# A two-layer decoder on eight cores: the first cross attention's scores in row tiles of 32, one head at a time

## The chip, the cores and the metric

One Trainium2 chip, eight cores; each core computes one batch row of the same program, with no exchange between them. The metric is device time in microseconds of the slowest core. Engines: TensorE (PE) multiplies, VectorE (DVE), ScalarE (ACT) and GpSimd (POOL) do element work, SyncE (SP) issues most of the DMAs.

## The reference

x is 8 x 100 x 256, the context 8 x 361 x 192, all float32, 16 heads of 16. The two layers are, cut to what matters:

```python
x = x + attn0(layernorm(x))                      # self attention, no bias, no mask
x = x + xattn0(layernorm(x), ctx, mask)          # cross attention: the stage that is changed
x = x + ffn0(layernorm(x))                       # shared expert + 16 routed experts
x = x + attn1(layernorm(x))                      # causal, biases, output projection
x = x + xattn1(layernorm(x), ctx)                # one head of 256
x = x + ffn1(layernorm(x))                       # 8 experts, top 2

def xattn0(x, context, mask):
    q = (x @ Wq), k = (context @ Wk), v = (context @ Wv)      # 16 heads of 16
    scores = einsum('bhid,bhjd->bhij', q, k) * 16 ** -0.5     # 100 x 361 for each head
    scores = where(mask, scores, -max)
    return (softmax(scores) @ v) @ Wo
```

## The kernel before

The program is one block for each engine, written by hand in the order in which each engine runs it; semaphores (`x0.*` for this stage) order the engines among each other. Nothing is moved by a scheduler: what stands first in an engine's queue and waits holds all that stands behind it.

Products that need more accuracy than one pass on rounded operands (type fp32r) are split: a rounded part ("h") and the remainder ("l"). q x k is then qh x kh + qh x kl + ql x kh. Other products run in float32, two records of PE to a matmul.

The first cross attention (`x0`), by its parts:

- Keys. `x0_keys` (L1130) gives 128 x 362 for each half of the heads (8 heads of 16 rows: KD = 2 halves). ACT rounds them to kTh (`rounded_keys`, L488), DVE takes the remainder kTl (`rest_of_keys`, L680). POOL copies kTh into the stack kS (`stack_rounded`, L372), and DVE puts 64 rows of kTl over one half of each copy (`stack_rests`, L758), so that a stack of 128 rows holds 64 rows of kh and 64 of kl.
- Queries. After the second layer norm (its reciprocal deviation `rstd` is POOL's, L343) PE projects four groups of four heads (`turned_product`, L1020); the weights wq0 come with each group's 64 columns twice. ACT rounds (L507), DVE takes remainders (L766). The queries are then staged with a mask for each head, so that a matmul over 128 rows sees one head only: qmh and qml, for the first group by DVE (`stage_queries`, L773 and L779), for the other three by POOL (L388).
- Scores (`x0_scores`, L1177 and L1178). Two matmuls of 128 rows x 362 columns for each head: qmh against the stack (qh x kh + qh x kl), qml against kTh (ql x kh). Four PSUM banks, so PE runs four heads ahead.
- Softmax. DVE adds the mask and takes the row's minimum (`x0_min`, L788; the scores are negated), ACT does the exponential and the row's sum (`x0_exp`, L513). PE transposes the 100 x 361 probabilities in three pieces (`x0_turn`, L1194), ACT or, for heads 3, 7, 11, 13 and 15, DVE copies them out (L520, L799).
- Values (`x0_values`, L1217): for a group of four heads, 12 matmuls into 32-row strips of one PSUM bank.
- Reciprocals of the sums: DVE's `x0_reciprocal` for four heads (L793, 100 x 4); `x0_turn_reciprocal` (L1206) makes from them, in four matmuls with 32 columns each, 128 x 100 in the layout of the values; DVE copies it (L810) and multiplies (`x0_output`, L806). `x0_project` (L1225) multiplies by Wo, and DVE adds to x (L840, `x_done`).

PE's order is: projections, four heads' scores, then for each h the scores of head h + 4 and the transposes of head h, with a group's reciprocals at h % 4 == 1 and its values at h % 4 == 3.

While this runs, ACT (L449) and POOL (L357, L359) round the weights of the first feed-forward and take their remainders. The weights of the last feed-forward go to memory that this stage uses; SP waits for `x_done` to reach 2, which is this stage's end, and then issues them (L301). `keep_warm` (L1000) issues matmuls on a tile of zeros whose result nobody reads.

The first self attention already multiplies in row tiles of 32: `scores` (L1054) slices queries and keys at rows 32 i to 32 i + 32, a tile holding two heads, with the keys spread by a mask called parity (L692).

Of the kernel before, what the change touches and what calls it, by code (L numbers as in the profile page):

```python
# [27 lines left out]
T, D = 100, 256  # L28
# [39 lines left out]
BY_DVE = (3, 7, 11, 13, 15)  # L68


def decoder(nc, x_in, ctx_in, mask_in, ident_in, hmask_in, causal_in,
# [8 lines left out]
    with stack:  # L80
# [76 lines left out]
        qTh, qTl = (at("scratch", n, [128, GROUPS, T], F32R) for n in ("qTh", "qTl"))  # L157
# [30 lines left out]
        kS = at("early", "kS", [128, GROUPS, SE], F32R)  # L188
        place["early"] = ROUND0
        wqkv0 = at("early", "wqkv0", [128, KD, 3 * D])  # L190
        wq0 = at("early", "wq0", [128, KD, 2 * D])
        wkv0 = at("early", "wkv0", [CK, 2, 2 * D])
        wo0 = at("early", "wo0", [128, GROUPS, D])
        qmh, qml = (at("early", n, [128, H, T], F32R) for n in ("qmh", "qml"))
# [25 lines left out]
        x0 = sems("x0", "k_mm kh kl stacked q_mm qh ql staged_dve staged_pool v_mm v_evac s_mm ttr exp rec tr_mm pt_evac pt_evac_dve stacked_pool r_mm r_evac pv_mm o_evac wo_mm mbias")  # L220
# [22 lines left out]
        BY_POOL = [(0, 3), (0, 4), (0, 5), (1, 0), (1, 1), (1, 2)]  # L243
# [14 lines left out]
        TWICE = slice(HPK, HPK + HG)  # L258
        QUERY_BANKS = (6, 7, 4, 5)
# [24 lines left out]
        def _(sp):  # L284
# [7 lines left out]
            for dst, src in ((wq0, wq0_in), (wo0, wo0_in)):  # L292
                sp.dma_start(dst[:], src).then_inc(ld.x0, 16)
# [43 lines left out]
        def _(pool):  # L337
# [32 lines left out]
            def stack_rounded(m):  # L370
                pool.wait_ge(x0.kh, m + 1)
                pool.tensor_copy(kS[:, 2 * m:2 * m + 2, :], kTh[:, m, :].bitcast(F32).unsqueeze(1).broadcast_to([128, 2, SE])) \  # L372
                    .then_inc(x0.stacked_pool, 1)

            stack_rounded(0)
# [7 lines left out]
            stack_rounded(1)  # L383

            for g in range(1, GROUPS):
                for dst, src, ready, heads in ((qmh, qTh, x0.qh, TWICE), (qml, qTl, x0.ql, slice(HG * (g % 2), HG * (g % 2) + HG))):
                    pool.wait_ge(ready, g + 1)
                    pool.tensor_tensor(dst[:, HG * g:HG * g + HG, :], src[:, g, :].bitcast(F32).unsqueeze(1).broadcast_to([128, HG, T]),  # L388
                                       hmask[:, heads].unsqueeze(2).broadcast_to([128, HG, T]), ALU.mult).then_inc(x0.staged_pool, 1)
# [35 lines left out]
        def _(act):  # L425
# [79 lines left out]
            for g in range(GROUPS):  # L505
                act.wait_ge(x0.q_mm, g + 1)
                act.activation(qTh[:, g, :], ps[:, QUERY_BANKS[g], 0:T], ACT.Copy, scale=-QSCALE).then_inc(x0.qh, 1)  # L507
            context_values(1)
            round_weights(0, 3)

            def x0_exp(h):
                act.wait_ge(x0.ttr, h + 1)
                act.activation(pX[:, h % RING, 0:S], pX[:, h % RING, 0:S], ACT.Exp, scale=-1.0, bias=mx[:, h:h + 1],  # L513
                               accum_out=sm[:, h:h + 1]).then_inc(x0.exp, 1)
# [7 lines left out]
            x0_exp(0)  # L522
            x0_exp(1)
# [112 lines left out]
        def _(dve):  # L636
# [117 lines left out]
            def stack_rests(m):  # L754
                dve.wait_ge(x0.kl, m + 1)
                dve.wait_ge(x0.stacked_pool, m + 1)
                for g, dst, rows in ((2 * m, slice(64, 128), slice(0, 64)), (2 * m + 1, slice(0, 64), slice(64, 128))):
                    dve.tensor_copy(kS[dst, g, :], kTl[rows, m, :].bitcast(F32)).then_inc(x0.stacked, 1)  # L758

            layer_norm(1)  # L760
            rest_of_keys(1)
            stack_rests(0)

            def rest_of_queries(g):
                dve.wait_ge(x0.qh, g + 1)
                dve.scalar_tensor_tensor(qTl[:, g, :], ps[:, QUERY_BANKS[g], 0:T], -QSCALE, qTh[:, g, :].bitcast(F32),  # L766
                                         ALU.mult, ALU.subtract).then_inc(x0.ql, 1)

            def stage_queries():

                queries = ps[:, QUERY_BANKS[0], 0:T]
                dve.wait_ge(x0.qh, 1)
                dve.scalar_tensor_tensor(qmh[:, 0:HG, :], queries.unsqueeze(1).broadcast_to([128, HG, T]), -QSCALE,  # L773
                                         hmask[:, TWICE].unsqueeze(2).broadcast_to([128, HG, T]), ALU.mult, ALU.mult) \
                    .then_inc(x0.staged_dve, 1)
                rest_of_queries(0)
                dve.wait_ge(x0.ql, 1)
                for i in range(2):
                    dve.tensor_tensor(qml[:, 2 * i:2 * i + 2, :], qTl[:, 0, :].bitcast(F32).unsqueeze(1).broadcast_to([128, 2, T]),  # L779
                                      hmask[:, 2 * i:2 * i + 2].unsqueeze(2).broadcast_to([128, 2, T]), ALU.mult) \  # L780
                        .then_inc(x0.staged_dve, 1)
# [682 lines left out]
```

## Time and profile before

| what | value |
|---|---|
| median of 3 runs | 149.65 us (148.81 to 152.13) |
| the profiled execution's own time | 149.0 us |
| its span, slowest core (core 7) | 147.1 us |
| spans of the eight cores | 145.4 to 147.1 us |
| granted TensorE clock | 1.00, on core 6 0.997 |
| HBM read | 26.82 MB |

The span goes from the first to the last instruction of a core; the execution's own time also holds what lies around it. The profile is that of core 7. Its chain of waits follows the work that ended last back from the end; its timelines give start, length, engine, line, output and inputs, and in brackets how long the engine had been idle and what ended that. A PE matmul's length in a timeline holds its passage through the array, so the distance between starts tells its cost, and that is what the chain's lengths show.

### The profile page before, as it was taken

How to read it: one execution, taken by the hardware profiler on the slowest of the kernel's cores; microseconds unless marked ns; L12 is line 12 of the kernel's file. 1: busy time of each engine (PE TensorE's matmuls, PEld its weight loads, DVE VectorE, ACT ScalarE, POOL GpSimd, SP SyncE). 2: the span in 40 equal slices, each digit the busy share in tenths (PEclk: the TensorE clock that was granted, in tenths of full speed). 3: DMA queues.
4: the chain of work that ended last, by engine and by line, in shares of the span. 5: the costliest groups of instructions: out<-in, count | busy, mean ns of one | idle time of the engine just before them, and what ended most of it. 6: DMA issues, size and time to landing. Idle time of an engine off the chain costs nothing.

```text
span 147.1 us, 2797 instructions; the slowest of 8 cores (145.4 to 147.1 us)
## 1 busy us (share of the span) xinstructions
PE 136.2 (93%) x977; PEld 107.7 (73%) x977; DVE 83.8 (57%) x230; ACT 94.0 (64%) x199; POOL 112.0 (76%) x106
## 2 busy tenths in 40 slices
PE   6799999879999997999999879999999999999992
PEld 2377868557765765957666344989999989999991
DVE  0578488987635547475912625354255796795241
ACT  3126336989996759983844869643369797794320
POOL 1400255999999999999995592999987999999900
PEclk9999999999999999999999999999999999999999
DMA  3839998997002999999800000003899999800000
GB/s 67 227 94 339 322 351 264 260 404 267 9 7 73 324 315 305 330 347 334 331 0 0 0 4 0 0 0 94 303 343 327 306 314 331 336 9 0 4 0 28
DMA packets 6509, 27.10 MB, mean 184 GB/s; under 512 B 1612, under 2 KB 3072, under 8 KB 4576
## 3 DMA queue, kind: packets, MB, share of 16 engines
q1 hardware_dynamic: 5936, 26.34, 54.5%
q10 hardware_dynamic: 560, 0.59, 1.5%
q8 instruction: 8, 0.13, 0.4%
q14 instruction: 5, 0.04, 0.1%
HBM read 26.82 MB, written 0.10 MB: 183 GB/s over the span
## 4 chain that ended last, share of the span: by engine, by line
PE 72%; DMA 10%; ACT 7%; DVE 5%; issue 2%; SPq 1%; POOL 0%; DVEq 0%; ACTq 0%
PE ps L1272 11%; PE ps L1273 11%; PE ps L1274 11%; DMA w_raw<-ffn_in 7%; PE ps L1020 4%; DMA wqkv<-wqkv_in 4%; PE ps L1300 4%; PE ps L1070 3%; PE ps L1194 3%; PE ps L1062 2%; ACT w_rounded L449 2%; PE ps L1054 2%; PE ps L1130 2%; PE ps L1217 2%; ACT pX L513 2%
## 5 line engine op out<-in xcount | busy, mean ns | idle before, releaser
L359 POOL TENSOR_TENSOR w_rest<-w_raw,w_rounded 128x704 fp32r<-128x704 f32 (+2 forms) x58 | 93.3, 1643 | 2.1 <-ACT w_rounded L449 1.6
L449 ACT ACTIVATE w_rounded<-w_raw 128x704 fp32r<-128x704 f32 (+2 forms) x60 | 42.4, 751 | 6.8 <-DMA w_raw<-ffn_in 6.8
L1272 PE MATMUL ps<-w_rounded,xh 128*100 128x352 f32 (+1 forms) x72 | 24.2, 336 | 0.6 <-POOL w_rest L359 0.6
L1273 PE MATMUL ps<-w_rest,xh 128*100 128x352 f32 (+1 forms) x72 | 24.0, 333 | 0.0
L1274 PE MATMUL ps<-w_rounded,xl 128*100 128x352 f32 (+1 forms) x72 | 23.9, 332 | 0.0
L1272 PE MATMUL ps<-w_rounded,hiddenTh 128*100 128x256 f32 x56 | 16.9, 302 | 0.0
L675 DVE TENSOR_TENSOR w_rest<-w_raw,w_rounded 128x704 fp32r<-128x704 f32 x8 | 12.4, 1546 | 6.8 <-ACT w_rounded L449 6.8
L1273 PE MATMUL ps<-w_rest,hiddenTh 128*100 128x256 f32 x56 | 15.8, 281 | 0.0
L936 DVE SCALAR_TENSOR_TENSOR hidden<-sg,comb,ps 100x352 f32<-100x352 f32 x16 | 9.1, 575 | 11.5 <-PE ps L1274 10.2
L1274 PE MATMUL ps<-w_rounded,hiddenTl 128*100 128x256 f32 x56 | 15.7, 280 | 0.0
L539 ACT ACTIVATE sg<-ps,rstd 100x352 f32<-100x352 f32 (+1 forms) x17 | 9.3, 554 | 6.5 <-PE ps L1274 6.5
L1272 PEld LDWEIGHTS ps<-w_rounded,xh 128*100 128x100 f32 x72 | 11.8, 164 | 1.5 <-POOL w_rest L359 1.0
L1274 PEld LDWEIGHTS ps<-w_rounded,xl 128*100 128x100 f32 x72 | 11.9, 165 | 0.7
L1273 PEld LDWEIGHTS ps<-w_rest,xh 128*100 128x100 f32 x72 | 11.8, 165 | 0.5
L343 POOL TENSOR_TENSOR rstd<-veps,mhalf 100x1 f32<-100x1 f32 x6 | 3.3, 555 | 11.0 <-DVE veps L657 8.3
L549 ACT ACTIVATE hiddenTh<-ps 128x300 fp32r<-128x300 f32 (+2 forms) x19 | 7.8, 411 | 5.5 <-PE ps L1300 5.5
L946 DVE TENSOR_TENSOR hiddenTl<-ps,hiddenTh 128x300 fp32r<-128x300 f32 (+2 forms) x19 | 8.7, 460 | 3.2 <-ACT hiddenTh L549 2.8
L1000 PE MATMUL ps<-idle 128*128 128x512 bf16 x28 | 9.0, 441 | 1.2 <-DVE idle L746 1.2
L513 ACT ACTIVATE pX<-pX,mx 100x361 f32<-100x361 f32 x16 | 9.4, 592 | 0.7 <-DVE mx L788 0.7
L1272 PEld LDWEIGHTS ps<-w_rounded,hiddenTh 128*100 128x100 f32 x56 | 9.2, 164 | 0.7 <-DVE hiddenTl L946 0.4
L1273 PEld LDWEIGHTS ps<-w_rest,hiddenTh 128*100 128x100 f32 x56 | 9.3, 166 | 0.0
L1274 PEld LDWEIGHTS ps<-w_rounded,hiddenTl 128*100 128x100 f32 x56 | 9.2, 165 | 0.0
(192 smaller groups left out, 259.2 us busy)
## 6 DMA issues: line engine op xcount, KB each, us to landing
w_raw<-ffn_in SPq DMA_DIRECT2D x12, 1088.0 KB, 8.6
w_raw<-ffn_in SPq DMA_DIRECT2D x3, 1536.0 KB, 16.6
w_raw<-ffn_in SPq DMA_DIRECT2D x4, 960.0 KB, 7.1
wqkv<-wqkv_in SPq DMA_DIRECT2D x1, 768.0 KB
wqkv<-wqkv_in ACTq DMA_DIRECT2D x2, 256.0 KB, 5.5
wq<-wq_in SPq DMA_DIRECT2D x1, 512.0 KB
wo<-wo_in SPq DMA_DIRECT2D x1, 512.0 KB
wkv<-wkv_in SPq DMA_DIRECT2D x2, 192.0 KB, 5.1
```

Of the source, the lines that this page charges most:

```text
L359: pool.tensor_tensor(rest[f][s][:, cols], raw[f][s][:, cols], rounded[f][s][:, cols].bitcast(F32), ALU.subtract).then_inc(weights[f].rest_ ...
L449: act.activation(rounded[f][s][:, cols], raw[f][s][:, cols], ACT.Copy).then_inc(weights[f].rounded, 1)
L513: act.activation(pX[:, h % RING, 0:S], pX[:, h % RING, 0:S], ACT.Exp, scale=-1.0, bias=mx[:, h:h + 1], accum_out=sm[:, h:h + 1]).then_inc( ...
L539: act.activation(gate if f == 0 and c > 0 else sg[c % len(sg)][:, 0:F.W], gate, ACT.Silu, scale=rstd[:, 0:1]).then_inc(q.silu, 1)
L549: act.activation(hiddenTh[c % 2][:, 0:n, :], ps[:, turned_bank(f, c), 0:n * T], ACT.Copy).then_inc(q.hT, 1)
L675: dve.tensor_tensor(rest[1][s][:, cols], raw[1][s][:, cols], rounded[1][s][:, cols].bitcast(F32), ALU.subtract) \
L936: dve.scalar_tensor_tensor(h, sg[c % len(sg)][:, 0:F.W], comb[:, e:e + 1], up, ALU.mult, ALU.mult) \
L946: dve.tensor_tensor(hiddenTl[c % 2][:, 0:n, :], ps[:, turned_bank(f, c), 0:n * T].rearrange("p (b t) -> p b t", b=n), hiddenTh[c % 2][:, 0 ...
L1000: pe.matmul(ps[:, bank, :], idle[:, 0:128], idle[:], start=True, stop=True)
L1272: pe.matmul(out, lh, rh, start=start, stop=False)
L1273: pe.matmul(out, lh, rl, start=False, stop=False)
L1274: return pe.matmul(out, ll, rh, start=False, stop=stop)
```

## The change

Scores are computed in row tiles of 32 as in the first self attention. A tile of 32 rows holds two heads; `spread_keys` on POOL writes kTh and kTl once with the even head's rows and once with the odd head's (kmh, kml, by parity), for each half two multiplies of 128 x 724 in place of one cast. The stack kS and the staged queries qmh and qml go. Each head's scores are three matmuls of 32 rows x 362 columns: qh x kmh, qh x kml, ql x kmh. The heads are taken in the order 0, 2, 1, 3 within a group (`ORDER`), so that neighbours lie in different tiles.

The queries are projected in two halves of 128 rows, without repeated columns: the first where the four groups stood, the second behind the first four heads' scores, followed by two idle matmuls. ACT rounds the second half between its first and second exponential, DVE takes its remainder behind its second minimum. The DMA of wq0 takes each group's 64 columns once, in pieces of 64.

The reciprocal is taken of each sum repeated 32 times (100 x 128, rinvW), and one transpose for each group takes the place of four matmuls. Two more pieces of the first feed-forward's weights are rounded by POOL instead of ACT.

```diff
+ORDER = [HG * g + j for g in range(GROUPS) for j in (0, 2, 1, 3)]
...
-        BY_POOL = [(0, 3), (0, 4), (0, 5), (1, 0), (1, 1), (1, 2)]
+        BY_POOL = [(0, 1), (0, 2), (0, 3), (0, 4), (0, 5), (1, 0), (1, 1), (1, 2)]
...
-        QUERY_BANKS = (6, 7, 4, 5)
+        QUERY_BANKS = (6, 7)
...
-            for dst, src in ((wq0, wq0_in), (wo0, wo0_in)):
-                sp.dma_start(dst[:], src).then_inc(ld.x0, 16)
+            once = wq0_in.rearrange("p k (g twice c) -> p k g twice c", g=GROUPS, twice=2)[:, :, :, 0, :]
+            sp.dma_start(wq0[:].rearrange("p k (g c) -> p k g c", g=GROUPS), once).then_inc(ld.x0, 16)
+            sp.dma_start(wo0[:], wo0_in).then_inc(ld.x0, 16)
...
-            stack_rounded(0)
+            def spread_keys(m):
+                for dst, src, ready in ((kmh, kTh, x0.kh), (kml, kTl, x0.kl)):
+                    pool.wait_ge(ready, m + 1)
+                    pool.tensor_tensor(dst[:, m], src[:, m, :].bitcast(F32).unsqueeze(1).broadcast_to([128, 2, SE]),
+                                       parity[:].unsqueeze(2).broadcast_to([128, 2, SE]), ALU.mult).then_inc(x0.spread, 1)
+
+            pool.wait_ge(scaled.parity, 1)
+            spread_keys(0)
             inverse_deviation(1)
...
-            stack_rounded(1)
-
-            for g in range(1, GROUPS):
-                for dst, src, ready, heads in ((qmh, qTh, x0.qh, TWICE), (qml, qTl, x0.ql, slice(HG * (g % 2), HG * (g % 2) + HG))):
...
+            spread_keys(1)
             rests(0, own[0][:9])
...
             context_values(1)
-            round_weights(0, 3)
+            round_weights(0, 1)
...
             x0_exp(0)
+            rounded_queries(1)
             x0_exp(1)
...
-                dve.reciprocal(rinv[:, HG * g:HG * g + HG], sm[:, HG * g:HG * g + HG]).then_inc(x0.rec, 1)
+                dve.reciprocal(rinvW[:, g, :].rearrange("t (h c) -> t h c", h=HG),
+                               sm[:, HG * g:HG * g + HG].unsqueeze(2).broadcast_to([T, HG, 2 * HD])).then_inc(x0.rec, 1)
...
-            stage_queries()
+            rest_of_queries(0)
...
             for h in range(AHEAD):
-                if h + 1 < GROUPS:
-                    rest_of_queries(h + 1)
                 x0_min(h)
-            stack_rests(1)
+                if h == 1:
+                    rest_of_queries(1)
...
-                pe.matmul(bank, qmh[:, h, :], kS[:, h // HG, :], start=True, stop=False)
-                pe.matmul(bank, qml[:, h, :], kTh[:, m, :], start=False, stop=True).then_inc(x0.s_mm, 1)
+                for p in (h,):
+                    tile, odd = ORDER[p] % HPK // 2, ORDER[p] % 2
+                    rows = slice(32 * tile, 32 * tile + 32)
+                    for q, k, q_ready, spread in ((qTh, kmh, x0.qh, 2 * m + 1), (qTh, kml, x0.qh, 2 * m + 2), (qTl, kmh, x0.ql, 2 * m + 2)):
+                        pe.wait_ge(q_ready, m + 1)
+                        pe.wait_ge(x0.spread, spread)
+                        last = pe.matmul(ps[0:T, p % BANKS, 0:SE], q[rows, m, :], k[rows, m, odd, :], start=k is kmh and q is qTh,
+                                         stop=q is qTl)
+                    last.then_inc(x0.s_mm, 1)
...
-                for j in range(HG):
-                    h = HG * g + j
-                    last = pe.matmul(ps[32 * j:32 * j + 32, 6 + g % 2, 0:T], rinv[:, h:h + 1].broadcast_to([T, 32]),
-                                     ident[0:T, 0:T], start=True, stop=True, skip_group_check=True)
-                last.then_inc(x0.r_mm, 1)
+                pe.transpose(ps[:, 6 + g % 2, 0:T], rinvW[:, g, :], ident[0:T, 0:T]).then_inc(x0.r_mm, 1)
...
             for h in range(BANKS):
                 x0_scores(h)
+            x0_queries(1)
+            keep_warm(2, 5)
             for h in range(H):
```

On PE, inside the loop, from the transposes of head 5 on (L1194) with the reciprocals of the first group (L1206, rinv) and the scores of heads 10 and 11, before:

```order
L1194 MATMUL ps<-ident,pX 128x100 x3
L1206 MATMUL ps<-ident,rinv 32x100 x4
L1177 MATMUL ps<-kS,qmh 100x362
L1178 MATMUL ps<-kTh,qml 100x362
L1194 MATMUL ps<-ident,pX 128x100 x3
L1177 MATMUL ps<-kS,qmh 100x362
L1178 MATMUL ps<-kTh,qml 100x362
L1194 MATMUL ps<-ident,pX 128x100 x3
L1217 MATMUL ps<-pXT,vS 32x100 x12
```

and the same place in the change (transposes L1170, scores L1154, reciprocals L1180, values L1190):

```order
L1170 MATMUL ps<-ident,pX 128x100 x3
L1180 MATMUL ps<-ident,rinvW 128x100
L1154 MATMUL ps<-kmh,qTh 100x362
L1154 MATMUL ps<-kml,qTh 100x362
L1154 MATMUL ps<-kmh,qTl 100x362
L1170 MATMUL ps<-ident,pX 128x100 x3
L1154 MATMUL ps<-kmh,qTh 100x362
L1154 MATMUL ps<-kml,qTh 100x362
L1154 MATMUL ps<-kmh,qTl 100x362
L1170 MATMUL ps<-ident,pX 128x100 x3
L1190 MATMUL ps<-pXT,vS 32x100 x12
```

Every head's scores are one matmul more and stand between two heads' transposes as before; the reciprocals are one matmul instead of four.

On POOL, around the rstd of the second layer norm (L343, in the change L344), before:

```order
L372 CAST kS<-kTh 128x724
L343 TENSOR_TENSOR rstd<-veps,mhalf 100x1
L378 TENSOR_SCALAR mbias<-mask 100x361
L381 CAST identR<-ident 100x100
L382 CAST causalR<-causal 100x400
L372 CAST kS<-kTh 128x724
L388 TENSOR_TENSOR qmh<-qTh,hmask 128x400
```

and in the change (the weights' remainders are w_rest):

```order
L374 TENSOR_TENSOR kmh<-kTh,parity 128x724
L374 TENSOR_TENSOR kml<-kTl,parity 128x724
L344 TENSOR_TENSOR rstd<-veps,mhalf 100x1
L381 TENSOR_SCALAR mbias<-mask 100x361
L384 CAST identR<-ident 100x100
L385 CAST causalR<-causal 100x400
L374 TENSOR_TENSOR kmh<-kTh,parity 128x724
L374 TENSOR_TENSOR kml<-kTl,parity 128x724
L360 TENSOR_TENSOR w_rest_73<-w_raw_70,w_rounded_76 128x512
```

Two multiplies stand ahead of rstd instead of one cast, the second of which waits for DVE's remainder of the keys; the six staged query parts behind are gone.

## Rows read from the trace of the kernel before

**Rows 1.** The page, its first part: busy us, share, instructions of each engine.
```profile
PE 136.2 (93%) x977; PEld 107.7 (73%) x977; DVE 83.8 (57%) x230; ACT 94.0 (64%) x199; POOL 112.0 (76%) x106
```

**Rows 2.** Chain of waits, first cross attention and its end: start us, us, what.
```profile
21.99 1.99 PE ps L1020 x16
23.98 0.47 PE ps L1150 x2
...
32.38 0.31 PE ps L1206 x8
32.69 0.34 PE ps L1177
...
33.20 0.26 PE ps L1194 x3
33.46 0.17 PE ps L1177
...
34.10 0.72 PE ps L1217 x24
...
38.61 0.67 PE ps L1194 x6
...
44.14 0.43 DVE x L840
...
44.98 9.64 DMA w_raw<-ffn_in
```

**Rows 3.** Windows: length, busy us (instructions) of PE, PEld, DVE, ACT, POOL; PEclk, DMA, GB/s.
```profile
27.04:38.60 11.56, 10.47 (x123) 7.74 (x123) 10.08 (x38) 10.66 (x36) 11.32 (x12) 1.00 0.76 272
38.60:44.59 5.99, 5.96 (x90) 3.95 (x88) 2.54 (x10) 5.41 (x13) 5.75 (x8) 1.00 0.01 4
```

**Rows 4.** Timeline of DVE: start us, us, what (idle before it, and its releaser).
```profile
27.53 1.94 DVE L758 CAST kS<-kTl 64x362 fp32r<-64x362 f32 x2
```

**Rows 5.** Timeline of PE, first heads of the cross attention.
```profile
24.68 0.38 PE L1177 MATMUL ps<-kS,qmh 128*100 128x362 f32 x1 [0.24 <-DVE qml L779]
24.89 0.33 PE L1178 MATMUL ps<-kTh,qml 128*100 128x362 f32 x1
...
26.22 0.33 PE L1178 MATMUL ps<-kTh,qml 128*100 128x362 f32 x1
27.04 0.39 PE L1194 MATMUL ps<-ident,pX 100*128 100x100 f32 x2 [0.49 <-DVE mx L788]
```

**Rows 6.** Chain of waits, self attentions: 32-row tiles (L1054), transposes (L1062), idle matmuls (L1000).
```profile
8.64 0.71 PE ps L1054 x7
...
10.84 0.51 PE ps L1054 x4
11.36 0.48 PE ps L1062 x4
...
14.36 0.35 PE ps L1062 x4
...
64.85 0.43 PE ps L1000 x2
```

**Rows 7.** Groups of instructions by form: count, busy us, mean ns, idle before.
```profile
L359 POOL TENSOR_TENSOR w_rest<-w_raw,w_rounded 128x512 fp32r<-128x512 f32 x22 | 28.6, 1317 | 0.5
...
L388 POOL TENSOR_TENSOR qmh<-qTh,hmask 128x400 fp32r<-128x400 f32 x3 | 2.6, 853 | 0.8 <-ACT qTh L507 0.8
...
L793 DVE RECIPROCAL rinv<-sm 100x4 f32<-100x4 f32 x4 | 0.7, 168 | 0.0
...
L733 DVE TENSOR_TENSOR ps<-ps,rinv 100x128 f32<-100x128 f32 x2 | 0.6, 300 | 0.1
...
L881 DVE RECIPROCAL ps<-ps 100x16 f32<-100x16 f32 x1 | 0.3, 267 | 0.0
```

**Rows 8.** Timeline of POOL around the second layer norm.
```profile
17.36 0.79 POOL L372 CAST kS<-kTh 128x724 fp32r<-128x724 f32 x1 [9.62 <-ACT kTh L488]
19.97 0.56 POOL L343 TENSOR_TENSOR rstd<-veps,mhalf 100x1 f32<-100x1 f32 x1 [1.82 <-DVE veps L657]
```

More of the change, by code:

```diff
@@ L156, in decoder @@
         rinvT = at("scratch", "rinvT", [128, GROUPS, T])
-        qTh, qTl = (at("scratch", n, [128, GROUPS, T], F32R) for n in ("qTh", "qTl"))
+        qTh, qTl = (at("scratch", n, [128, KD, T], F32R) for n in ("qTh", "qTl"))
+        rinvW = at("scratch", "rinvW", [T, GROUPS, 128])
+        scratch_end = max(scratch_end, place["scratch"])
         place["scratch"] = SCRATCH
@@ L187, in decoder @@
         place["early"] = ROUND0
-        kS = at("early", "kS", [128, GROUPS, SE], F32R)
-        place["early"] = ROUND0
         wqkv0 = at("early", "wqkv0", [128, KD, 3 * D])
-        wq0 = at("early", "wq0", [128, KD, 2 * D])
+        wq0 = at("early", "wq0", [128, KD, D])
         wkv0 = at("early", "wkv0", [CK, 2, 2 * D])
         wo0 = at("early", "wo0", [128, GROUPS, D])
-        qmh, qml = (at("early", n, [128, H, T], F32R) for n in ("qmh", "qml"))
+        kmh, kml = (at("early", n, [128, KD, 2, SE], F32R) for n in ("kmh", "kml"))
         kTh, kTl = (at("early", n, [128, KD, SE], F32R) for n in ("kTh", "kTl"))
@@ L219, in decoder @@
         att = [sems("a0", att_names), sems("a1", att_names + "bias aT_mm aT_evac wo_mm")]
-        x0 = sems("x0", "k_mm kh kl stacked q_mm qh ql staged_dve staged_pool v_mm v_evac s_mm ttr exp rec tr_mm pt_evac pt_evac_dve stacked_pool r_mm r_evac pv_mm o_evac wo_mm mbias")
+        x0 = sems("x0", "k_mm kh kl spread q_mm qh ql v_mm v_evac s_mm ttr exp rec tr_mm pt_evac pt_evac_dve r_mm r_evac pv_mm o_evac wo_mm mbias")
         x1 = sems("x1", "k_mm k_evac m_mm m_evac v_mm v_evac s_mm mx exp rec tr_mm pt_evac pv_mm")
@@ L504, in _, with rounded_queries @@
             turned_x(1)
-            for g in range(GROUPS):
-                act.wait_ge(x0.q_mm, g + 1)
-                act.activation(qTh[:, g, :], ps[:, QUERY_BANKS[g], 0:T], ACT.Copy, scale=-QSCALE).then_inc(x0.qh, 1)
+            def rounded_queries(m):
+                act.wait_ge(x0.q_mm, m + 1)
+                act.activation(qTh[:, m, :], ps[:, QUERY_BANKS[m], 0:T], ACT.Copy, scale=-QSCALE).then_inc(x0.qh, 1)
+            rounded_queries(0)
             context_values(1)
-            round_weights(0, 3)
+            round_weights(0, 1)
             def x0_exp(h):
@@ L513, in x0_exp @@
                 act.activation(pX[:, h % RING, 0:S], pX[:, h % RING, 0:S], ACT.Exp, scale=-1.0, bias=mx[:, h:h + 1],
-                               accum_out=sm[:, h:h + 1]).then_inc(x0.exp, 1)
+                               accum_out=sm[:, ORDER[h]:ORDER[h] + 1]).then_inc(x0.exp, 1)
             def x0_evac(h):
@@ L751, in _, with rest_of_queries @@
             self_attention(0)
[L754 to L758, printed above, removed]
             layer_norm(1)
             rest_of_keys(1)
[L762 to L766, printed above, removed]
+            def rest_of_queries(m):
+                dve.wait_ge(x0.qh, m + 1)
+                dve.scalar_tensor_tensor(qTl[:, m, :], ps[:, QUERY_BANKS[m], 0:T], -QSCALE, qTh[:, m, :].bitcast(F32),
                                          ALU.mult, ALU.subtract).then_inc(x0.ql, 1)
[L769 to L781, printed above, removed]
             def x0_min(h):
@@ L1154, in _, with x0_queries @@
             turned_x(1)
-            for g in range(GROUPS):
-                if g == 2:
-                    pe.wait_ge(x0.v_evac, 1)
-                turned_product(QUERY_BANKS[g], wq0, 128 * g).then_inc(x0.q_mm, 1)
+            def x0_queries(m):
+                turned_product(QUERY_BANKS[m], wq0, 128 * m).then_inc(x0.q_mm, 1)
+            x0_queries(0)
             x0_middle_values(1).then_inc(x0.v_mm, 1)
@@ L1190, in x0_turn @@
                     evacuated(h - 2)
-                else:
-                    pe.wait_ge(x0.ql, 3 + h)
                 for t in range(KT):
@@ L1200, in x0_turn_reciprocal @@
                 if g == 0:
[L1201 removed]
+                    pe.wait_ge(x0.ql, KD)
                 if g >= 2:
                     pe.wait_ge(x0.o_evac, g - 1)
[L1204 to L1208 removed]
+                pe.transpose(ps[:, 6 + g % 2, 0:T], rinvW[:, g, :], ident[0:T, 0:T]).then_inc(x0.r_mm, 1)
             def x0_values(g):
@@ L1216, in x0_values @@
                         h = HG * g + j
-                        last = pe.matmul(ps[32 * j:32 * j + 32, 6 + g % 2, 0:T], vS[:, t, h, :], pXT[:, h % TURNED, t, :],
+                        i = ORDER[h] % HG
+                        last = pe.matmul(ps[32 * i:32 * i + 32, 6 + g % 2, 0:T], vS[:, t, ORDER[h], :], pXT[:, h % TURNED, t, :],
                                          start=t == 0, stop=t == KT - 1, skip_group_check=True)
```

16 lines of the change are left out of this document (removed).

## The prediction, made before the changed kernel was run

> **What bounds the kernel now.** I read the page first, then the chain of waits, then a window for each part of the stage that the change touches, then single instructions in it. The page gives TensorE (PE) 93% of the span [rows 1], but that is an average over stages; what this stage's end releases has to come from the chain. There the reader is to see two links: VectorE (DVE) adds the stage's result to x from 44.14 on, and the transfer of the last feed-forward's weights, which SyncE holds back until then, starts at 44.98 and is itself a link of 9.64 us [rows 2]. So a microsecond won or lost before 44.57 moves that transfer, and all that follows, one to one. Inside the stage, from the first head's transposes to the thirteenth's (27.04 to 38.60), PE is busy 10.47 of 11.56 us; in the rest, to 44.59, 5.96 of 5.99 [rows 3]. ScalarE (ACT) has 10.66 in the first window, with overlapping accumulator reads counted in, and DVE 10.08, of which 1.94 are two copies of key remainders that the change drops [rows 3, 4]. From 32.38 to 38.61 every link shown of the chain is on PE [rows 2]. PE is the engine to count on.
>
> **Two prices that the sum turns on.** First, what it costs PE to change the array's form. While PE goes between scores and transposes at full height, a score matmul takes 0.17 and three transposes 0.26 us [rows 2]; the score matmuls from 24.89 to 26.22 stand 0.166 us apart (eight steps) [rows 5]. The first score matmul behind the reciprocals' 32-column matmuls takes 0.34 instead of 0.17 [rows 2]: that switch costs 0.17. The same shows for tiles of 32 rows, which the first self attention uses: its four transposes right behind such tiles take 0.48, the same four behind full-height work 0.35, so 0.13 [rows 6]. I take 0.17 for each switch, in and out, because that row ends in a score matmul. Today a head's scores and transposes cost 2 x 0.17 + 0.26 = 0.60. In the change each head's three tile matmuls stand alone between two heads' transposes: 0.17 + 3 x 0.166 + 0.17 + 0.26 = 1.10 us.
>
> Second, the reciprocal, now of 100x128 elements (each sum repeated 32 times) instead of 100x4. Four elements take 168 ns, sixteen 267 [rows 7]: 8.25 ns for each further one, hence 168 + 124 x 8.25 = 1190 ns. If that slope did not hold, it would cost what a 100x128 multiply does, 300 ns [rows 7]; that is the low end. I take 1.19, as both rows are of the operation itself.
> The Trainium skill (VectorE: DVE Perf Modes, "First, the fixed hardware budget") says that the reciprocal is an iterative divide with a repeat count of 8; with the 0.96 GHz that the page gives, an estimate from it is 128 x 8 / 0.96 GHz = 1.07 us. By it the sum below would be 0.2 us smaller.
>
> **The change part by part**, on the profiled execution (span 147.1, its own time 149.0, which is 0.65 below the median of the three runs, 149.65):
>
> 1. Spread keys on GpSimd (POOL). Two multiplies of 128x724 stand where one cast of 0.79 us stood, ahead of the second layer norm's rstd in POOL's queue. A 128x400 multiply with the same kind of operands takes 853 ns [rows 7], so 853 x 724 / 400 = 1.54 each. From 17.36 they end at 20.45; rstd started at 19.97, after POOL had waited 1.82 us for DVE [rows 8]. Behind rstd are the normalised x, its transposes and the query projection, all on the path: +0.5. The ends: 0 if they are as quick as the cast (done by 18.94); +1.1 at the rate of the dense multiply (1317 ns for 512 columns [rows 7], so 1.86 each, done at 21.08). The pair for the second half of the keys takes 3.1 us more behind rstd and three short operations; the head at place 8, which first reads it, has its scores about 4 us after the first transposes: hidden. POOL's six query multiplies go and two weight casts come; both lie beside PE.
>
> 2. Front. Today the projection is 16 records (two to a matmul) in 1.99 us, then come 0.47 for the middle context values [rows 2]; the first scores start at 24.68, 2.70 us after the projection's start, having waited for DVE's staged queries [rows 5]. Now it is 4 records (0.50), the same 0.47, and some 0.1 for a semaphore; rounding on ACT and remainder on DVE, of 128x100 each, lie beside the values and the first two matmuls. 1.1 instead of 2.70: -1.6. The transfer of the query weights is halved in bytes and cut into smaller pieces; PE showed no wait for it, so it stays hidden.
>
> 3. First four heads, to the first transposes. Today 24.68 to 27.04, 2.36 us [rows 5]. Now twelve tile matmuls. Tiles do run side by side: eight records of 200 columns in four tiles (the chain shows seven) end after 0.71, four in two tiles after 0.51 [rows 6], so the further four cost 0.05 each, where the projection's 100-column records stand 0.12 apart [rows 2]. Neighbouring heads sit in different tiles (order 0, 2, 1, 3), but PE keeps its order, so only a head's last matmul and the next head's first can overlap: nine places of 0.166, 1.5 us (twelve, 2.0, if none does). Then a switch (0.17), the second projection (0.50), two idle matmuls (0.43 [rows 6]), a switch, the fifth head's scores (0.50), a switch: 3.44 us, +1.1 (far end +1.6). Up to here -1.6 + 0.5 + 1.1 = 0: the front's gain is used up.
>
> 4. Loop, from the first head's transposes to the thirteenth's. Today 27.04 to 38.61, 11.57 us, 1.1 of them without PE, behind the DVE copies that now go [rows 3, 4]. Now PE's own work: transposes 12 x 0.26, switches and scores 11 x (0.34 + 0.50), two value groups of 0.72 [rows 2], two reciprocal transposes of 0.09 (a third of 0.26): 3.12 + 9.24 + 1.44 + 0.18 = 13.98. The 0.31 us of 32-column matmuls for the reciprocals [rows 2] are gone in that. DVE has for four heads at most four minima, an eviction, a reciprocal of 1.19 and two short operations, about 4.0, under PE's 4.7. +2.4.
>
> 5. Tail. Today 38.61 to 44.57, 5.96 us. The third reciprocal holds the PE transpose that stands ahead of the fifteenth head's; the fourth stands ahead of DVE's eviction of the last head, which the last value group waits for. Each is 1.0 longer: +2.0. PE saves 0.31 - 0.09 twice, and 0.3 of the first lies beside the turns of the thirteenth and fourteenth heads: +1.3. With a 300 ns reciprocal -0.3.
>
> Sum: 0 + 2.4 + 1.3 = +3.7. The profiled execution would take 149.0 + 3.7 = 152.7, the median 149.65 + 3.7 = 153.3.
>
> **The rivals.**
> A, not slower: switches to and from the 32-row tiles are free. Place: the 24 switches of heads 4 to 15 and the one behind the first four heads. Item 3 loses 3 x 0.17 = 0.5; PE's loop falls to 13.98 - 22 x 0.17 = 10.2, DVE's to at most 12.0, between them say 10.8, so item 4 is -0.8: -0.5 - 0.8 + 1.3 = 0, 149.6. It takes a switch under 0.02 to be no slower. For it: no row shows such a matmul of rounded operands in a tile. Against: both kinds of tile show a price [rows 2, 6].
> B, the reciprocal stays near 300 ns. Item 5 becomes -0.3: +2.1, 151.7. For it only the plain multiply's row.
> C, tiles of successive heads overlap fully, also across the transposes, so that a head's scores cost 0.25 and not 0.50: 12 x 0.25 = 3.0 less, +0.7, 150.3. For it, the order of heads puts neighbours in different tiles; against it, transposes over 100 rows stand between them.
> The Trainium skill (TensorEngine Tiling (Array Packing), "Theoretical Speedup") gives up to four times the speed for 32 rows, which would make C the result; its "Key Properties" have the engine drain at a change of mode, and the 0.34 against 0.17 agrees with that.
> D, PE's granted clock falls to its lower level, 1.2 GHz, in the loop, since PE now stands in switches for 0.34 of each 1.10 us. Then 0.76 us of streaming per head doubles: 12 x 0.76 = 9.1 more, 162.4. Against: the clock stayed at 1.00, its level of 2.4 GHz, through the loop with its 1.1 us of idle PE [rows 3].
>
> **How the numbers follow.** Forecast 0.68, A 0.12, B 0.13, C 0.03, D 0.04. The forecast's own range: low with rstd not late (-0.5) and switches at 0.13 (24 x 0.04 = 1.0), 151.8; high with rstd 1.1 late (+0.6), no overlap among the first heads (+0.5) and 0.6 for waits that these add behind each other, 155.0. The range of 150.2 to 155.0 takes in B and C and the ways between A and the forecast, and leaves out A and D. 2% of 149.65 is 3.0, about what can be told from no change: above 152.65 is slower. Of the forecast's 0.68 some 0.54 lies above it, and D's 0.04: 0.58. Its rest and most of A, B and C are within 2%: 0.38. For faster 0.04 are left, A with the front's gain kept as well.
>
> **What would show it.** Right: first transposes near 27.0; a head's first tile matmul at 0.34 and the three transposes behind at 0.4; 1.1 us from head to head; reciprocals of 1.2 us; rstd at about 20.5; DVE's addition to x near 47.8. Wrong: heads 0.85 us apart (A), a reciprocal under 0.5 (B), a granted clock under 1.00 between 25 and 42 (D), or a stage that ends late while the total does not, which would break the one-to-one step.

## The result, and the profile after

The changed kernel takes 161.45 us (median of 6 executions; the lowest is 159.87), the kernel before 149.67 beside it. The ratio is 1.072, with a 95% interval of 1.067 to 1.077: slower, by 10.8 us as the ratio has it (the medians lie 11.8 apart) and not by the 3.7 of the forecast. Executions in which single cores were disturbed are left out of the ratios here and below, but not of the medians. The profiled execution took 160.94 us, its span is 159.1 on core 7, 12.0 longer than before.

First the page: busy time of each engine (against [rows 1]), and the granted clock of PE in forty slices of the span (tenths of full speed, about 4 us to a slice).

```profile
PE 150.8 (95%) x959; PEld 116.7 (73%) x959; DVE 84.1 (53%) x221; ACT 93.7 (59%) x195; POOL 112.3 (71%) x104
...
PEclk9999999655555899888899999999999999999999
```

PE is busy for 14.6 us more, with 18 instructions fewer, and its weight loads (PEld) for 9.0 more; DVE, ACT and POOL are within 0.3 of where they were. And the clock, which before stood at 9 in all forty slices, reads 6 and then 5 from the eighth slice to the thirteenth. The windows say the same by stretch, as in [rows 3]: length, busy us of PE, PEld, DVE, ACT and POOL, then the clock.

```profile
26.00:28.50 2.50, 2.50 (x16) 1.60 (x15) 1.71 (x9) 2.31 (x7) 2.38 (x3) 1.00 0.49 176
28.50:30.00 1.50, 1.50 (x7) 0.91 (x6) 0.48 (x3) 1.44 (x6) 1.42 (x3) 0.57 1.02 320
30.00:50.00 20.00, 20.00 (x112) 13.31 (x113) 9.78 (x30) 8.49 (x27) 11.53 (x17) 0.50 0.34 127
50.00:53.00 3.00, 3.00 (x33) 2.06 (x31) 1.86 (x6) 2.91 (x6) 0.00 (x0) 0.57 0.00 0
53.00:56.00 3.00, 3.00 (x34) 1.89 (x33) 1.20 (x4) 1.14 (x3) 0.00 (x0) 1.00 0.03 5
...
64.00:80.00 16.00, 15.33 (x94) 12.04 (x92) 8.08 (x20) 11.51 (x19) 15.27 (x12) 0.82 1.00 329
```

A little over 2 us into the loop of heads PE falls from its level of 2.4 GHz to that of 1.2, and it stays there for nearly all of the stage, although from 30 us on it is busy 20.00 of 20.00 us. All eight cores do this, for 17 to 24 us each. The chain of waits, against [rows 2], has the price on every head:

```profile
21.55 0.65 PE ps L999 x4
22.19 0.46 PE ps L1129 x2
22.65 1.85 PE ps L1154 x11
...
26.21 0.41 PE ps L1170 x3
26.62 0.67 PE ps L1154 x3
27.30 0.41 PE ps L1170 x3
...
28.76 1.15 PE ps L1154 x3
29.91 0.69 PE ps L1170 x3
...
48.02 1.19 PE ps L1170 x6
...
55.16 0.43 DVE x L819
...
56.00 9.45 DMA w_raw<-ffn_in
```

Three heads cost 1.08 us each (0.67 + 0.41), from 28.76 on each costs 1.84 (1.15 + 0.69). From the first transposes to the thirteenth head's (26.21 to 48.02) it is 21.81 us against 11.57 before; the tail to DVE's addition to x is 7.14 against 5.53. The last feed-forward's transfer starts at 56.00 instead of 44.98, 11.02 us later, and the end comes 12.0 later, so 1.0 is added behind it, where this execution has a stretch at 0.82 (64 to 80 us); that stretch was not pursued.

The cores do not all come to this stage at the same time, so two runs are best compared from its input on. The reader is to take the start of DVE's `veps`, which rstd waits for: in the kernel before it lies between 18.95 and 19.73 on the eight cores, and on each of them the addition to x starts 24.41 to 24.43 later. On core 7 it was

```profile
19.73 0.16 DVE L657 TENSOR_SCALAR veps<-ps 100x1 f32<-100x1 f32 x1
```

before and is 19.12 now (below). From there to x it takes 36.04 us now, so 11.6 more; x itself starts only 11.02 later because this core came to the stage 0.6 earlier.

Other steps of the forecast can be read here too. The reciprocals, and POOL's queue around the second layer norm [rows 7, 8]:

```profile
31.03 0.94 DVE L772 RECIPROCAL rinvW<-sm 100x128 f32<-100x128 f32 x1
```
```profile
18.18 1.39 POOL L374 TENSOR_TENSOR kml<-kTl,parity 128x724 fp32r<-128x724 f32 x1
19.12 0.16 DVE L657 TENSOR_SCALAR veps<-ps 100x1 f32<-100x1 f32 x1
19.53 0.55 POOL L344 TENSOR_TENSOR rstd<-veps,mhalf 100x1 f32<-100x1 f32 x1
```

### The profile page after: what moved, and what is told of

It is laid out like the page before. It is cut to its first block, busy times and chain, and to the rows that moved or that the text cites. A ratio compares the mean times of both kernels' runs of the same rounds, so it can differ in the third digit from the quotient of the medians.

```text
span 159.1 us, 2777 instructions; the slowest of 8 cores (155.3 to 159.1 us)
## 1 busy us (share of the span) xinstructions
PE 150.8 (95%) x959; PEld 116.7 (73%) x959; DVE 84.1 (53%) x221; ACT 93.7 (59%) x195; POOL 112.3 (71%) x104
## 4 chain that ended last, share of the span: by engine, by line
PE 74%; DMA 11%; DVE 5%; ACT 5%; issue 2%; POOL 0%; SPq 0%; DVEq 0%; ACTq 0%
DMA w_raw<-ffn_in 11%; PE ps L1154 9%; PE ps L1247 8%; PE ps L1248 8%; PE ps L1249 8%; PE ps L1170 6%; PE ps L979 5%; PE ps L999 4%; PE ps L1049 3%; PE ps L1190 3%; PE ps L1275 3%; PE ps L1041 2%; ACT w_rounded L446 2%; PE ps L1033 2%; PE ps L1109 2%
## 5 line engine op out<-in xcount | busy, mean ns | idle before, releaser
L446 ACT ACTIVATE w_rounded<-w_raw 128x704 fp32r<-128x704 f32 (+2 forms) x58 | 41.4, 756 | 6.1 <-DMA w_raw<-ffn_in 6.0
L344 POOL TENSOR_TENSOR rstd<-veps,mhalf 100x1 f32<-100x1 f32 x6 | 3.3, 554 | 24.7 <-DVE veps L650 17.5
L675 DVE TENSOR_TENSOR w_rest<-w_raw,w_rounded 128x704 fp32r<-128x704 f32 x8 | 13.2, 1644 | 5.4 <-ACT w_rounded L446 5.4
L915 DVE SCALAR_TENSOR_TENSOR hidden<-sg,comb,ps 100x352 f32<-100x352 f32 x16 | 9.1, 576 | 11.6 <-PE ps L1249 10.2
L767 DVE CUSTOM_DVE_ANT_0 pX<-ps,mbias 100x361 f32<-100x361 f32 x16 | 8.2, 530 | 11.1 <-PE ps L1154 11.1
L519 ACT ACTIVATE pXT<-ps 128x300 f32<-128x300 f32 x11 | 4.6, 419 | 11.7 <-PE ps L1170 11.6
L979 PE MATMUL ps<-idle 128*128 128x512 bf16 x30 | 10.1, 456 | 1.2 <-DVE idle L746 1.2
L1170 PEld LDWEIGHTS ps<-ident,pX 100*128 100x128 f32 x48 | 7.0, 201 | 5.6 <-ACT pX L512 3.4
L1170 PE MATMUL ps<-ident,pX 100*128 100x100 f32 x48 | 11.0, 366 | 0.0
```

The lines of the kernel that those rows point to most:

```text
L446: act.activation(rounded[f][s][:, cols], raw[f][s][:, cols], ACT.Copy).then_inc(weights[f].rounded, 1)
L675: dve.tensor_tensor(rest[1][s][:, cols], raw[1][s][:, cols], rounded[1][s][:, cols].bitcast(F32), ALU.subtract) \
L915: dve.scalar_tensor_tensor(h, sg[c % len(sg)][:, 0:F.W], comb[:, e:e + 1], up, ALU.mult, ALU.mult) \
L979: pe.matmul(ps[:, bank, :], idle[:, 0:128], idle[:], start=True, stop=True)
L1170: last = pe.transpose(ps[:, 4 + h % 2, T * t:T * t + T], pX[:, h % RING, 128 * t:128 * t + 128], ident[0:T, 0:T])
```

## The experiments

Two theories stood after this result. The first: the clock falls because the loop's score matmuls use few rows of the array. The second, the reason that rival D gave: it falls because PE stands in the switches between tiles and transposes. Beside them the terms that the forecast did count were still to be measured at full clock. Experiments 1, 2 and 4 ran once each and 3 twice, so they are read from their traces, core by core; the kernel before took 153.85 us beside them, with one core at a mean clock of 0.933.

**1. Tiles of 64 rows.** Same instructions, same switches, twice the rows. The separation of the two heads that then share a tile is left out.

```diff
-                    rows = slice(32 * tile, 32 * tile + 32)
+                    rows = slice(64 * (tile // 2), 64 * (tile // 2) + 64)
```

> The change with score tiles of 64 rows instead of 32: each matmul sums two heads of one parity, so the scores are not the reference's; count and length of the instructions and the changes of form stay. In the changed kernel's profile the granted clock is 1.00 until about 28, then 0.50 until about 52; a head takes 1.08 us before the fall and 1.85 after. If the few rows at work bring the clock down, it stays at 1.00, a head stays near 1.08, the transfer of the last weights starts near 48 and the time is about 153. If PE's standing still at each change of form brings it down, it falls as before and the time is 159 to 162.

Measured: 152.19 us. The clock is 1.00 in the whole stage on every core. Core 1, a window of the loop and the chain (start, us, what):

```profile
29.00:38.00 9.00, 9.00 (x73) 6.04 (x73) 6.80 (x22) 6.86 (x22) 8.60 (x11) 1.00 0.77 277
```

```profile
23.17 2.14 PE ps L1154 x12
...
27.02 0.41 PE ps L1170 x3
27.43 0.66 PE ps L1154 x3
28.09 0.41 PE ps L1170 x3
...
40.56 0.87 DVE rinvW L772
...
42.62 0.87 DVE rinvW L772
...
46.92 0.43 DVE x L819
```

A head costs 1.07 here to the end, within 0.01 of the first three heads of the change. The addition to x starts at 46.92, 2.78 later than before [rows 2] and 8.24 earlier than in the change. So the switches alone do not bring the clock down, and this kernel shows what the counted terms come to without the fall. The third and the fourth reciprocal stand in the chain, as item 5 had them.

**2. All 128 rows.** No switch is left between scores and transposes; the separation of the heads is left out.

```diff
-                    rows = slice(32 * tile, 32 * tile + 32)
+                    rows = slice(0, 128)
```

> The change with score matmuls over all 128 rows, still three for each head: each sums the eight heads of one parity, so the scores are not the reference's; there is no change of form between scores and transposes. Both theories of the clock (few rows, changes of form) say 1.00 throughout; then a head costs 3 x 0.166 + 0.26 = 0.76 us, the transfer starts near 44 to 45, the time is 148 to 150. If the third matmul, the reciprocal or the new front brings the clock down, it falls here too and the time is above 155. What is measured at 1.00 also gives the price of the changes of form: 1.08 less 0.76.

Measured: 148.81 us, clock 1.00 in the stage. The transposes of successive heads (timeline of PE, core 1):

```profile
26.58 0.42 PE L1170 MATMUL ps<-ident,pX 100*128 100x100 f32 x3
...
27.34 0.42 PE L1170 MATMUL ps<-ident,pX 100*128 100x100 f32 x3
```

A head costs 0.76. Against the 1.07 of the tiles of 64 that is 0.31 for a switch in and a switch out, 0.15 each, near the 0.17 of the forecast; over the stage x is 3.2 us earlier (43.70). That a change of tile form drains PE, as the Trainium skill has it (TensorEngine Tiling (Array Packing), "Key Properties"), fits these 0.15 us.

**3 and 4. An idle matmul ahead of the transposes of each of the first twelve heads,** once of full height, once in a tile of 32 rows; 512 columns each, on zeros, read by nobody.

```diff
+                if h + BANKS < H:
+                    keep_warm(1, 4 + h % 2)
```
```diff
+                if h + BANKS < H:
+                    pe.matmul(ps[:, 4 + h % 2, :], idle[0:32, 0:128], idle[0:32, :], start=True, stop=True)
```

> The change with one idle full-height matmul of 512 columns ahead of each of the first twelve heads' transposes. If the clock is held, a head costs 1.08 + 0.22 = 1.30 us, 2.6 us more than the change without the fall, the transfer starts near 51 and the time is about 156. If it falls all the same, a head costs 1.85 + 0.43 = 2.28 us and the time is 164 to 167. Few rows: held. Changes of form: held or not, the share of standing still falls from 0.34 of 1.08 to 0.34 of 1.30.

> The same idle matmul at the same place, but in a tile of 32 rows, so that PE's work and standing still in time are those of the run with full height. If few rows at work bring the clock down, it falls here though it was held there: 164 to 167. If standing still does, both runs end alike.

Measured, full height: 154.76 us, a head costs 1.24, the clock holds 1.00 from 26 to 42 us on all cores, although PE has more to do than in the change. (A second execution took 161.05, with mean clocks of 0.94 and 0.91 on two cores; it has no trace.) Measured, 32 rows: 161.51 us. Windows of the slowest core of each, columns as above, first full height, then 32 rows:

```profile
29.00:38.00 9.00, 9.00 (x73) 5.92 (x73) 6.46 (x19) 5.71 (x19) 8.68 (x10) 1.00 0.74 269
```

```profile
26.00:29.00 3.00, 3.00 (x22) 1.83 (x21) 2.03 (x8) 2.45 (x10) 2.92 (x4) 1.00 0.71 254
29.00:38.00 9.00, 9.00 (x38) 5.41 (x38) 4.19 (x15) 4.60 (x16) 8.60 (x10) 0.59 0.81 277
```

The clock falls on every core, as in the change, with more work on PE than the change has. At full clock this idle matmul cost nothing, since it ran beside the score tile of another row strip (heads 1.07 apart). What separates 1 from the change is the height of the score tiles alone: in this loop it is the few rows at work that bring the clock down, not the switches. 3 and 4 agree with that: more work in 32 rows did not hold the clock, work at full height did. As a pair they are less clean, since the full-height matmul also takes 0.17 of its own on each head (1.24 against 1.07), in which PE does not stand.

**5. Two heads at once.** The scores of heads h and h + 1 are issued together, their matmuls taking turns between two row tiles; nothing is left out.

```diff
-                    pe.wait_ge(x0.ttr, h - BANKS + 1)
-                for p in (h,):
...
+                    pe.wait_ge(x0.ttr, h - BANKS + 2)
+                for q, k, q_ready, spread in (...):
...
+                    for p in (h, h + 1):
```

> The change with two heads' scores issued together, their six tile matmuls taking turns between two row tiles, so that the loop switches the array's form half as often and two tiles work at once; nothing is left out. Theory (few rows at work bring the granted clock down, and two tiles at once count as 64 rows): the clock stays at 1.00 through the loop; tiles of two heads overlap, so a pair costs 0.17 + 3 x 0.17 + 0.17 + two heads' transposes 0.52 = about 1.4 us, 0.7 per head, DVE's addition to x starts at 43.5 to 45.0 and the time is 149 to 151. If tiles at once do not overlap, 0.95 per head, x at 46 and 151.5. Rival (whatever stands in 32-row tiles counts as 32 rows): the clock falls to 0.50 as in the change, x at 50 or later, 156 or more.

Measured: 153.33 us (150.69 to 162.03; for the kernel before beside it 150.92, 148.49 to 154.93). Neither theory's outcome as a whole: of the eight cores of the profiled execution four lose the clock in the loop, four keep it. In each of the six executions two to six cores show a mean clock under 0.96; of the seven of the kernel before, three have one such core. Two of the traced cores, from 30 to 38 us:

```profile
core 0: us, PE busy (x) PEld busy (x) DVE busy (x) ACT busy (x) POOL busy (x), PEclk, DMA share, GB/s
30.00:38.00 8.00, 7.68 (x98) 5.25 (x97) 7.14 (x25) 7.49 (x26) 7.68 (x9) 1.00 0.73 241
...
core 2: us, PE busy (x) PEld busy (x) DVE busy (x) ACT busy (x) POOL busy (x), PEclk, DMA share, GB/s
30.00:38.00 8.00, 8.00 (x61) 5.68 (x60) 4.56 (x17) 4.92 (x17) 7.68 (x9) 0.50 0.76 280
```

The four that keep it add to x at 42.28 to 42.81, earlier than the kernel before (43.38 to 44.15 over its cores); the four that lose it at 45.98 to 46.93. From veps to x the four that keep it take 23.14, 1.3 less than the kernel before. Six matmuls in two tiles take the time of three (timeline, core 0):

```profile
24.86 0.41 PE L1154 MATMUL ps<-kmh,qTh 32*100 32x362 f32 x2
...
25.54 0.74 PE L1171 MATMUL ps<-ident,pX 100*128 100x100 f32 x6
26.20 0.41 PE L1154 MATMUL ps<-kmh,qTh 32*100 32x362 f32 x2
```

From 24.86 to 26.20 is 1.34 us for two heads. That is what rival C hoped for; the change as written could not have it, since transposes stood between the tiles. But the clock is at the edge, and the slowest core decides.

**6 and 8. Reciprocals of 100x4 sums, repeated by a DVE copy,** in the kernel of the pairs (6) and in the kernel before with one transpose per group (8).

```diff
-                dve.reciprocal(rinvW[:, g, :]..., sm[...].unsqueeze(2).broadcast_to([T, HG, 2 * HD])).then_inc(x0.rec, 1)
+                dve.reciprocal(rinv[:, HG * g:HG * g + HG], sm[:, HG * g:HG * g + HG]).then_inc(x0.rec, 1)
+                dve.wait_ge(x0.rec, g + 1)
+                dve.tensor_copy(rinvW[:, g, :]..., rinv[...].unsqueeze(2).broadcast_to([T, HG, 2 * HD])).then_inc(x0.recw, 1)
```

> The kernel of the pairs, with the reciprocal taken of 100x4 sums and then repeated by a DVE copy into the 100x128 tile. Theory: what the reciprocal of 100x128 costs is its elements; instead of 0.94 us DVE spends 0.17 and a copy of about 0.25, so each of the last two reciprocals is 0.4 to 0.5 us shorter and x starts 0.5 to 1.0 us earlier than with the pairs alone; time 0.5 to 1.0 us below it. Rival (the reciprocal is hidden by other work): no difference above 0.2 us.

> The kernel before with one transpose per group, but the reciprocal of 100x4 sums, repeated by a DVE copy into the 100x128 tile. Theory: DVE pays only a copy of about 0.25 us per group, PE saves the switches to 32-column matmuls (0.2 to 0.5 us a group), so DVE's addition to x comes 0 to 0.8 us earlier than before, time 148.8 to 149.7. Rival (the two cancel): within 0.3 us of the kernel before.

Both missed. With the pairs, cores at full clock add to x at 42.39 to 43.10, no earlier than without the copy (150.44 us, median of four; three of the eight cores traced lose the clock; the one execution with no core under 0.96 took 147.41). In the kernel before x comes at 44.88 to 47.57 (median over the cores 46.27, against 43.83 without the edit); the median of its four executions is 156.92 us, the lowest 151.03. The copy, for which 0.25 us had been put, took 0.57 to 1.36 on core 1. Timelines of DVE and of POOL in 8, core 1:

```profile
35.76 1.36 DVE L797 COPY rinvW<-rinv 100x128 f32<-100x128 f32 x1
...
38.56 0.25 DVE L815 COPY rinvT<-ps 128x100 f32<-128x100 f32 x1
...
39.77 1.16 DVE L797 COPY rinvW<-rinv 100x128 f32<-100x128 f32 x1
...
42.26 0.57 DVE L797 COPY rinvW<-rinv 100x128 f32<-100x128 f32 x1
```
```profile
35.74 1.29 POOL L361 TENSOR_TENSOR w_rest<-w_raw,w_rounded 128x512 fp32r<-128x512 f32 x1
...
37.66 1.28 POOL L361 TENSOR_TENSOR w_rest<-w_raw,w_rounded 128x512 fp32r<-128x512 f32 x1
...
39.58 1.27 POOL L361 TENSOR_TENSOR w_rest<-w_raw,w_rounded 128x512 fp32r<-128x512 f32 x1
...
41.48 1.27 POOL L361 TENSOR_TENSOR w_rest<-w_raw,w_rounded 128x512 fp32r<-128x512 f32 x1
```

The reader is to add start and length. The copies end at 37.12, 40.93 and 42.83, and POOL's subtraction under way at their start ends at 37.03, 40.85 and 42.75: each copy ends 0.08 to 0.09 us behind it, however early it began. The copy from PSUM at 38.56 lies inside such a subtraction too (37.66 to 38.94) and takes its 0.25. On other cores a copy ends as closely behind one of POOL's casts (core 3: 39.53 behind 39.45), and where it began together with a subtraction (core 3, 35.61 and 35.60) it took 0.23, and the subtraction 1.37 instead of 1.28. The Trainium skill (SBUF — State Buffer, "SBUF: two separate sides") has DVE, in a mode that uses two ports, and GpSimd share a pair of ports as an exclusive lock, held for a whole instruction by the one that starts first; these ends agree.

In 8, two cores (2 and 4) also lose the clock, between 32 and 39 us, although their scores use all 128 rows. Windows of core 2:

```profile
30.00:32.00 2.00, 1.40 (x10) 0.77 (x8) 1.97 (x8) 2.00 (x9) 2.00 (x3) 1.00 0.84 301
32.00:34.00 2.00, 1.28 (x7) 1.19 (x7) 1.78 (x6) 1.61 (x6) 1.92 (x3) 0.56 0.66 252
34.00:36.00 2.00, 2.00 (x27) 1.67 (x29) 1.58 (x8) 1.57 (x5) 1.92 (x3) 0.50 0.65 237
```

PE had been idle there for 0.60 and 0.72 of 2.00 us; core 1, with 0.74 and 0.84, kept the clock. So tiles of few rows are not the only way to the lower level, and a PE that waits is not cleared by experiment 1, where it was busy 9.00 of 9.00 us. This was not pursued.

**7. The reciprocals of the change alone,** in the kernel before.

```diff
-                dve.reciprocal(rinv[:, HG * g:HG * g + HG], sm[:, HG * g:HG * g + HG]).then_inc(x0.rec, 1)
+                dve.reciprocal(rinvW[:, g, :]..., sm[...].unsqueeze(2).broadcast_to([T, HG, 2 * HD])).then_inc(x0.rec, 1)
...
-                    last = pe.matmul(ps[32 * j:32 * j + 32, 6 + g % 2, 0:T], rinv[:, h:h + 1].broadcast_to([T, 32]), ...)
+                pe.transpose(ps[:, 6 + g % 2, 0:T], rinvW[:, g, :], ident[0:T, 0:T]).then_inc(x0.r_mm, 1)
```

> The kernel before with the change's reciprocals alone: 100x128 elements each, and one transpose per group in place of four 32-column matmuls. Theory: the granted clock stays at 1.00; DVE pays 0.77 us more per group, hidden for the first two, on the path for the third and fourth, PE saves 0.2 to 0.5 us per group with the 32-column switches. Tail +0.5 to +1.3, loop -0.3 to -0.6: DVE's addition to x at 44.2 to 45.0, time 149.6 to 150.6. Rival (the reciprocals make up a good part of the change's loss): 2 us or more slower.

Measured: 150.60 us, ratio 1.012 (1.006 to 1.018), under the 2% that tell a change from none. Timelines of PE and of DVE, core 5:

```profile
38.62 0.77 PE L1197 MATMUL ps<-ident,pX 100*128 100x100 f32 x6
```
```profile
45.01 0.42 DVE L843 TENSOR_TENSOR x<-x,ps 100x256 f32<-100x256 f32 x1 [0.77 <-PE ps L1224]
```

The tail, from the thirteenth head's transposes to x, takes 6.39 where before it took 5.59 (38.55 to 44.14), so 0.8 more; the loop is 0.2 shorter (11.28 against 11.51). From veps to x that is 0.6 more (24.98 to 25.00 against 24.41 to 24.43 over the cores). The ratio comes to 1.8 us, 0.9 at its low end; where the rest arises was not followed.

**9 and 10. Pairs with the reciprocals of the kernel before,** and the same with one idle matmul of full height ahead of the transposes of each of the first six pairs.

```diff
+                if h % 2 == 0 and h + BANKS < H:
+                    keep_warm(1, 4 + h % 2)
```

> The pairs with the reciprocals of the kernel before (100x4 sums, four 32-column matmuls per group); nothing is left out. Theory: the wide reciprocal costs the tail 0.5 to 1 us, so where a core keeps the clock its addition to x starts at 41.4 to 42.0 (pairs 42.3 to 42.8). As two 32-row tiles at work stand near the edge, the clock falls on some cores of many executions, and the slowest core decides: 150 to 154. Rival (the 32-column matmuls cost as much as the wide reciprocal): 42.3 or later.

> The same with one idle matmul of full height and 512 columns ahead of the transposes of each of the first six pairs. Theory (the clock stays up while full-height work stands between the tiles): 1.00 on every core through the loop; each idle matmul adds at most 0.2 us, partly where PE waits for the transposed scores' copies, so the addition to x starts at 42.2 to 43.2 and the time is 147.5 to 149, 0 to 1.5 us below the kernel before. Rival (full height once per two heads is too little): the clock falls on some cores as without it, 150 or more.

Measured, without it: 154.49 us, ratio 1.033 (1.028 to 1.039). In the profiled execution seven cores keep the clock and add to x at 41.61 to 42.21, near the 41.4 to 42.0 expected; from veps that is 22.5, 0.6 less than the pairs of experiment 5. Core 5 loses the clock at about 28.5 us and adds at 50.57. In each of the eight executions one to five cores show a mean clock under 0.96. Measured, with it: 148.07 us beside 149.01 of the kernel before, ratio 0.993 (0.990 to 0.996). Core 5 without it, and core 2 with it, from 29 to 38 us:

```profile
29.00:38.00 9.00, 9.00 (x71) 6.22 (x70) 4.22 (x20) 5.39 (x19) 8.60 (x10) 0.50 0.84 284
```
```profile
29.00:38.00 9.00, 8.88 (x130) 6.15 (x130) 5.94 (x25) 8.29 (x29) 8.68 (x10) 1.00 0.75 266
```

With it all eight cores of the profiled execution hold 1.00 there, x comes at 41.88 to 42.68, and two of six executions have one core under 0.96 (of the kernel before beside it, two of eleven). The six idle matmuls cost 0.3 us from veps to x (22.77 against 22.50, means over the cores that keep the clock). They also fill time in which PE waited: from 26 to 29 us it is busy 2.95 to 2.97 of 3.00 with them, 2.21 to 2.63 without. So 9 and 10 do not tell whether their height or the filled time holds the clock. This version is 0.7% faster than the kernel before, which is under 2%, where the change is 7.2% slower; it keeps the change's tiles, front and second projection, and drops its order of one head at a time and its reciprocals.

## Why the prediction was wrong

The sign was right, and so was the place; the size missed because of the clock.

**The step that failed** is in item 4, and the sentence against D on which it rests: every duration of the loop was taken from rows at 2.4 GHz, and the clock was held safe because before "the clock stayed at 1.00, its level of 2.4 GHz, through the loop with its 1.1 us of idle PE". That row speaks of standing still. What the change altered was something else, the number of rows at work, and no row of the loop before had that. So item 4's loop took 21.81 us and not 13.98. D was the case that came, at 0.04, and its time was near: 162.4. Between the kernel of experiment 1 and the change the loop differs by 21.8 - 13.6 = 8.2 us, the tail by 0.9. That this comes to D's 9.1 is in part luck: D doubled twelve heads and nothing else, while in the change nine heads ran at the lower level (9 x 0.77 = 6.9), and the value groups, the reciprocals' transposes and the tail, which D left out, made up the rest. And D's reason is refuted for this loop: the kernel of experiment 1 stands in the same switches and keeps the clock.

The other steps, with what they measured at full clock:

- Item 1, rstd 0.5 late: 0.2. The multiplies took 1.39 and not 1.54, and rstd began 0.25 us behind its input's end (19.28), where before it was 0.08.
- Item 2, from the projection to the first scores in 1.1: 1.10. The front's gain is there.
- Item 3, first four heads to the first transposes in 3.44: 3.56 in the change. Tiles of neighbouring heads overlap at their border as forecast; in experiment 1 they can't, and it takes 3.85.
- Item 4, 13.98 for the loop, a head 1.10: 13.63 and 1.07 in experiment 1.
- Item 5, +1.3: +0.8 in experiment 1 (6.34 against 5.59), and +0.8 in the tail of experiment 7, for the reciprocals alone. The mechanism held (both reciprocals stand in the chain); the term was too large, 0.94 us and not 1.19. The estimate of 1.07 from the Trainium skill (VectorE: DVE Perf Modes, "First, the fixed hardware budget") was nearer to it than the slope of two small forms.

At full clock, in experiment 1, the sum is +2.9 from veps to x against the +3.7 forecast: items 1, 4 and 5 came out smaller, by 0.3, 0.35 and 0.5, item 3 by 0.4 larger, of which the change itself paid 0.1. With D's 9.1 on top the change would have been 11.7 later; 11.6 was measured.

What the chip looks at when it lowers the clock these runs do not say: only which loops kept it (128 rows, 64 rows, 32 rows with full-height matmuls between) and which did not (32 rows alone, or with further 32-row matmuls). Why some cores lose it with pairs and others don't, and why two cores lost it in experiment 8 with 128 rows, stays open.

## What to carry to other kernels

A row tile that is filled one at a time buys nothing and can cost the clock: before narrowing PE's matmuls in a long loop, ask what full-height work is left between them. Here several tiles at once (experiments 5 and 9) and an idle matmul of full height (3) each stayed slower in the median than the kernel before beside them; both together, with the old reciprocals, came out just under it (10). When a forecast takes durations from the trace of before, the condition under which they hold (the granted clock) is a term of its own, and a change in how PE is filled is a reason to doubt it. A wide reciprocal made to save PE a switch can stand in the tail of a chain: it cost 0.8 us there, 0.6 over the stage.

## What the runs showed of the hardware

- PE busy 20.00 of 20.00 us ran at a granted clock of 0.50 while its scores were tiles of 32 rows; the same loop with 64 rows stayed at 1.00. In the traced execution one full-height matmul of 512 columns for each two heads held 1.00 in the loop on all cores, where without it core 5 went to 0.50.
- With scores of 128 rows two cores went to 0.50 too, after PE had been idle for 0.60 and 0.72 of 2.00 us (experiment 8, core 2); the cause is not shown.
- At the lower level a head's scores and transposes took 1.84 us against 1.07, while DVE's reciprocal kept its 0.94.
- Six tile matmuls in two tiles took the time of three in one (0.68 us with the switch behind them).
- A DVE copy between two places of SBUF that began while a subtraction or cast of POOL ran ended 0.08 to 0.09 us behind it and took up to 1.36 us for it, against 0.23 where it began together with one; a copy from PSUM (0.25) and the 100x128 reciprocal (0.94) did not wait.
